# A graph network kernel: how many tiles the neighbour lists run ahead of the aggregation

## The chip, the cores and the metric

The kernel runs on one core of a Trainium2 chip. The metric is the device time of one execution in microseconds (us). Time before the change: 1045.78 us, the median of 3 runs (1044.35 to 1049.6).

## The reference, cut to what matters

Four graph layers run one after the other on 4096 nodes with 256 features each; `adj` is a sparse symmetric 0/1 matrix with its diagonal set. After each layer the result is added to its input and normalised over the features.

```python
# layer 0: mean over the neighbours, as a dense product
mask = (adj > 0); deg = sum(mask, axis=1)
agg = mask @ x / maximum(deg, 1)
x1 = layernorm(x + relu(concat(x @ W_self + b_self, agg @ W_nb + b_nb) @ W_comb + b_comb))
# layer 1: 8 heads, scores Q.K of the neighbours only, hard maximum, sum of the picked V
# layer 2: one head, softmax over the neighbours only
# layer 3: one feature summed over the neighbours (dense), a projection, relu
```

Layers 1 and 2 need for each node only the rows of its neighbours, of which there are few (at most 15 besides itself). So the kernel makes for each node a list of its neighbours, and these two layers gather rows by such lists.

## The kernel before, in words

Nodes are handled in T = 32 tiles of P = 128. The program has a first stage (layer 0 and the lists), layer 1, layer 2 and layer 3. The change touches only the first stage. In it each engine runs its own program, written out in a fixed order, and the engines meet at semaphores.

**GpSimd (POOL)** loads the 32 adjacency tiles (`load(t)`, L293, a transfer that converts int32 to fp8). Load t may start when tile t-4 has been packed (`words_done`). All tiles stay in SBUF. After the loads POOL waits until the nodes are ranked (`ranked` at 2), then `make_table` issues 32 scatters (L314) that sort the lists by their length in DRAM, waits for them and reads the table back (L318). Then `clear` waits for the end of the aggregation (`agg_done` at 32), sets two regions to zero (L323, L324), waits for VectorE's own clearing (`cleared` at 2) and for the last stores of layer 0 (`st_out`), and only then starts layer 1's gathers (L1136).

**TensorE (PE)** runs over the tiles `a`. Tile a is 32 matmuls (L495), c = 0 to 31, of the adjacency with the prepared rows, 512 columns each. Between them other work is placed by the value of c: at c = 2 `turn(a-2)` transposes a finished tile (L451, waits for `x1_ready`, which ScalarE gives), at c = 6 `project(a-2)` (L462 to L464), at c = 12 `own(a)` (L445, L446), and at c = 4 the first `pack(t)` of this tile (L422: 32 narrow matmuls that pack the neighbour bits of tile t into words). Where a tile has two packs, the second stands at c = 16. `pack(t)` waits for `words_taken` at t: VectorE must have begun list t-1 and copied its words, because there is a single bank for words. A tile starts only when VectorE has finished `y` of the tile before the last (`y_ready` at a-1).

**VectorE (DVE)** runs over the same `a`: first `post(a-1)` (L724 to L739: relu, residual and moments of the aggregated tile a-1), then `lists(t)` for each t in `packs_of(a)` (L675 to L667: twice 16 largest keys, with the decoding between). When all lists are made, `classes()` (L742 to L756) follows in the iteration `LISTED`, and `ranks()` (L760 to L779) after the `post` of the iteration `LISTED + 1`; TensorE's `count()` (L468, L469) stands between these two, in tile LISTED + 1 at c = 8. At the end DVE clears a region (L805). Layer 1 on DVE begins with L1320 and L1324, and its first product with gathered rows is L1334.

**ScalarE (ACT)** runs over the same `a` too: `high(a-1)` (L526), `turned(a-2)` (L530), `normalize(a-1)` (L536 to L552, gives `x1_ready`), `projections(a-2)` (L557, L558).

**SyncE (SP)** loads the tiles' own rows (L351) and stores each finished tile (L356, L357); it goes on to layer 1's weights (L1118) when all stores have landed.

Which list belongs to which aggregated tile is said by one function, `ahead(a)`: `packs_of(a)` is the range from `ahead(a-1)` up to `ahead(a)`. Before the change tiles 6, 12, 18 and 24 have two lists, the others one, and the last list (31) belongs to tile 26; tiles 27 to 31 have none.

Of the kernel before, what the change touches and what calls it, by code (L numbers as in the profile page):

```python
# [29 lines left out]
T = N // P  # L30
# [102 lines left out]
def build_program(nc, dram, out):  # L133

    with ExitStack() as ctx:
# [137 lines left out]

        def ahead(a):

            return min(T, a + 2 + a // 6)

        def packs_of(a):
            return range(ahead(a - 1) if a else 1, ahead(a))

        LISTED = min(a for a in range(T) if ahead(a) == T)

        def rows(ap, t):
# [1716 lines left out]
```

## Time and profile before

| | |
|---|---|
| median of 3 runs | 1045.78 us |
| profiled execution, its own time | 1049.03 us |
| its span, first to last instruction | 1047.2 us |
| busy share of the span | PE 77%, DVE 66%, POOL 42%, ACT 32% |
| mean granted TensorE clock | 0.896 |
| the first stage, up to the first gather of layer 1 | 431.5 us |

The span is one execution recorded on the chip. Busy shares are averages over four layers of different kinds; for this change only the first stage and its end count. A matmul's end is modelled in the profile, so a busy PE isn't PE at its peak. An idle time in square brackets is what the engine sat idle before the row, with what ended it.

### The profile page before, as it was taken

How to read it: one execution, taken by the hardware profiler on the slowest of the kernel's cores; microseconds unless marked ns; L12 is line 12 of the kernel's file. 1: busy time of each engine (PE TensorE's matmuls, PEld its weight loads, DVE VectorE, ACT ScalarE, POOL GpSimd, SP SyncE). 2: the span in 40 equal slices, each digit the busy share in tenths (PEclk: the TensorE clock that was granted, in tenths of full speed). 3: DMA queues.
4: the chain of work that ended last, by engine and by line, in shares of the span. 5: the costliest groups of instructions: out<-in, count | busy, mean ns of one | idle time of the engine just before them, and what ended most of it. 6: DMA issues, size and time to landing. Idle time of an engine off the chain costs nothing. (4 is left out here: it accounts for less than half of the span.)

```text
span 1047.2 us, 14762 instructions
## 1 busy us (share of the span) xinstructions
PE 801.8 (77%) x4416; PEld 530.0 (51%) x4416; DVE 692.3 (66%) x2178; ACT 338.7 (32%) x938; POOL 435.6 (42%) x436
## 2 busy tenths in 40 slices
PE   6979999999999997227787889845666677643884
PEld 5735555555555453116665667624444445432763
DVE  4687778888888833367888899804654556741475
ACT  0513333234332343000112223324443444421375
POOL 1400000000000066777777777257777777730000
PEclk9989999999999998559899999967888988986987
DMA  8666787867873132556888989543479644415012
GB/s 282 68 71 114 120 136 119 135 129 126 128 128 87 62 114 90 152 168 197 243 267 270 279 296 299 171 144 115 120 140 178 162 133 151 137 50 183 1 66 95
DMA packets 77950, 155.15 MB, mean 148 GB/s; under 512 B 13041, under 2 KB 41715, under 8 KB 77872
## 3 DMA queue, kind: packets, MB, share of 16 engines
q0 software_dynamic: 31200, 95.35, 43.8%
q1 hardware_dynamic: 46672, 58.87, 16.3%
q8 instruction: 35, 0.57, 0.2%
q14 instruction: 43, 0.35, 0.1%
HBM read 184.28 MB, written 34.77 MB: 209 GB/s over the span
## 5 line engine op out<-in xcount | busy, mean ns | idle before, releaser
L495 PE MATMUL ps<-s_region,s_adj 128*128 128x512 f16 x1024 | 244.2, 382 | 0.0
L1136 POOL DMA_INDIRECT s_region<-x,s_region x143 | 150.2, 1050 | 69.4 <-issue 42.4
L495 PEld LDWEIGHTS ps<-s_region,s_adj 128*128 128x128 fp8e4 x1024 | 98.4, 98 | 115.3 <-issue 20.4
L1490 PE MATMUL ps<-s_region,s_cf 128*128 128x256 f32 x350 | 104.0, 457 | 63.5 <-ACT s_region L1522 63.5
L1136 POOL DMA_INDIRECT s_region<-rows,s_region x133 | 133.6, 1004 | 43.4 <-issue 40.3
L1548 DVE CUSTOM_DVE_ANT_0 ps<-s_region 128x256 f32<-128x256 f32 x175 | 69.0, 457 | 104.3 <-DMA s_region<-x,s_region 103.9
L293 POOL DMA_DIRECT2D s_adj<-in_adj_tiles x32 | 17.4, 543 | 263.2 <-PE ps L422 233.5
L1490 PEld LDWEIGHTS ps<-s_region,s_cf 128*128 128x128 f32 x350 | 75.9, 228 | 90.3 <-ACT s_region L1522 62.7
L1522 ACT ACTIVATE s_region<-s_region 128x256 f32<-128x256 f32 x175 | 73.3, 496 | 1.0
L1226 PE MATMUL ps<-s_region,s_cf 128*128 128x256 f32 x266 | 68.6, 412 | 0.0
L1334 DVE TENSOR_TENSOR s_region<-s_region,ps 128x1280 f32<-128x1280 f32 (+8 forms) x24 | 39.1, 1631 | 39.0 <-DMA s_region<-rows,s_region 36.8
L1226 PEld LDWEIGHTS ps<-s_region,s_cf 128*128 128x128 f32 x266 | 55.9, 210 | 9.3
L536 ACT ACTIVATE s_stat<-s_stat 128x1 f32<-128x1 f32 x32 | 6.5, 203 | 151.6 <-DVE s_stat L739 151.6
L1759 PE MATMUL ps<-s_weights,s_region 128*128 128x256 f32 x128 | 40.7, 447 | 11.2 <-ACT s_region L1806 10.6
L1502 PE MATMUL ps<-s_weights,s_region 128*128 128x256 f32 x128 | 36.5, 408 | 15.1 <-ACT s_region L1526 15.1
L1136 POOL DMA_INDIRECT s_adj<-rows,s_region x42 | 42.2, 1004 | 12.8 <-issue 12.5
L526 ACT ACTIVATE s_region<-ps,s_rdeg 128x256 f32<-128x256 f32 x32 | 15.2, 474 | 76.8 <-issue 62.5
L1396 DVE TENSOR_TENSOR s_region<-s_region,ps 128x1280 f32<-128x1280 f32 (+8 forms) x24 | 39.2, 1632 | 0.8
L1455 POOL DMA_INDIRECT yst<-s_region x32 | 32.9, 1028 | 15.8 <-issue 7.9
L1377 DVE TENSOR_REDUCE s_region<-s_region 128x40 f32<-128x1280 f32 (+8 forms) x24 | 38.7, 1614 | 0.1
L1296 ACT ACTIVATE s_comb<-ps 128x256 f32<-128x256 f32 x32 | 12.3, 384 | 78.6 <-PE ps L1234 74.2
L1224 PE MATMUL ps<-s_region,s_cf 128*128 128x256 f32 x48 | 17.1, 439 | 26.8 <-DVE s_region L1396 26.7
(243 smaller groups left out, 1588.3 us busy)
## 6 DMA issues: line engine op xcount, KB each, us to landing
s_adj<-in_adj_tiles POOLq DMA_DIRECT2D x38, 512.0 KB, 8.7
rows<-s_region SPq DMA_DIRECT2D x32, 264.0 KB, 2.5
s_region<-in_xx SPq DMA_DIRECT2D x32, 256.0 KB, 5.5
rows<-s_region SPq DMA_DIRECT2D x32, 256.0 KB, 3.2
s_region<-yst SPq DMA_DIRECT2D x4, 1032.0 KB, 9.2
s_adj<-in_xT SPq DMA_DIRECT2D x4, 1024.0 KB, 9.2
x<-s_comb SPq DMA_DIRECT2D x32, 128.0 KB, 4.2
q<-s_weights SPq DMA_DIRECT2D x32, 128.0 KB, 4.5
```

Source lines behind the costliest of these rows:

```text
L495: mm = pe.matmul(BANK_A[a % 2], adj8[:, a, c, :], xp[:, c, :], start=(c == 0), stop=(c == T - 1))
L1136: pool.indirect_dma_start(out=out_ap, out_offset=None, in_=src, in_offset=bass.IndirectOffsetOnAxis(ap=idx, axis=0), bounds_check=last, oo ...
L1226: mm = pe.matmul(bank, ident, block[:, k, D:2 * D], start=False, stop=(k == CAPS[t]))
L1334: dve.tensor_tensor(keys, keys, q, ALU.mult).then_inc(S["multiplied"], 1)
L1377: front(dve.tensor_reduce(lg3, block[:, :, 0:D].rearrange("p s (h n) -> p s h n", n=HD), AX.X, ALU.add))
L1396: dve.tensor_tensor(values, values, pk3.rearrange("p s (h o) -> p s h o", o=1).to_broadcast([P, n, H, HD]), ALU.mult).then_inc(S["picked"], 1)
L1455: pool.indirect_dma_start(out=yst, out_offset=bass.IndirectOffsetOnAxis(ap=tabw[:, t, 2 * SLOTS:2 * SLOTS + 1], axis=0), in_=y2[t % YB], i ...
L1490: mm = pe.matmul(bank, ident, block[:, k, :], start=(k == 0), stop=(k == CAPS[t]))
L1502: mm = pe.matmul(ps[:, 2, 0:D], turnt[:, k * P:(k + 1) * P], both2[k], start=(k == 0), stop=(k == KD - 1))
L1522: act.activation(block[:, k, :], block[:, k, :], ACT.Copy, scale=p[:, k:k + 1]).then_inc(S["weighed"], 1)
L1548: ins = dve.tensor_tensor_reduce(spare, block[:, k, :], qb[t % LANES], 1.0, 0.0, ALU.mult, ALU.add, lg[t % 2][:, k:k + 1])
L1759: mm = pe.matmul(bank, x3T[v][:, k * P:(k + 1) * P], w3s[:, k, :], start=(k == 0), stop=(k == KD - 1))
```

## The change

One line: `ahead(a)` grows by one more tile after each three tiles instead of each six.

```diff
         def ahead(a):
 
-            return min(T, a + 2 + a // 6)
+            return min(T, a + 2 + a // 3)
 
         def packs_of(a):
             return range(ahead(a - 1) if a else 1, ahead(a))
```

All that uses `ahead` moves with it, on TensorE (the packs), on VectorE (the lists, `classes`, `ranks`) and through `LISTED` (`count`). Tiles with two lists are now 3, 6, 9, 12, 15, 18 and 21, list 31 belongs to tile 23 (`LISTED`), and tiles 24 to 31 have none. No instruction is added or removed.

## Rows read from the trace of the kernel before

**Rows 1.** Windows: busy us (count) of each engine, clock, DMA share.
```profile
core 0: us, PE busy (x) PEld busy (x) DVE busy (x) ACT busy (x) POOL busy (x), PEclk, DMA share, GB/s
76.00:84.00 8.00, 8.00 (x51) 4.04 (x52) 6.56 (x23) 1.83 (x7) 0.53 (x1) 0.61 0.52 47
100.00:300.00 200.00, 198.22 (x1505) 108.39 (x1504) 159.42 (x547) 68.19 (x218) 11.15 (x21) 1.00 0.80 129
```

**Rows 2.** Waits of VectorE, 89.9 to 356 us: us in total, times, longest.
```profile
DVE s_region L724 <- ACT s_region L526: 3.4, 3, 1.4
```

**Rows 3.** Timeline of VectorE, 150 to 175 us: start, duration.
```profile
151.90 0.17 DVE L675 TENSOR_REDUCE s_stat<-ps 128x1 f32<-128x32 f32 x1
...
158.62 0.48 DVE L724 SCALAR_TENSOR_TENSOR s_region<-ps,s_rdlow,s_region 128x256 f32<-128x256 f32 x1
...
161.30 0.17 DVE L675 TENSOR_REDUCE s_stat<-ps 128x1 f32<-128x32 f32 x1
...
168.69 0.48 DVE L724 SCALAR_TENSOR_TENSOR s_region<-ps,s_rdlow,s_region 128x256 f32<-128x256 f32 x1
```

**Rows 4.** Timeline of TensorE: own (L446) of tiles 3, 6, 7, 28, 31.
```profile
95.31 0.27 PE L446 MATMUL ps<-s_region 128*128 128x256 bf16 x1
...
127.49 0.27 PE L446 MATMUL ps<-s_region 128*128 128x256 bf16 x1
...
139.01 0.27 PE L446 MATMUL ps<-s_region 128*128 128x256 bf16 x1
...
371.29 0.27 PE L446 MATMUL ps<-s_region 128*128 128x256 bf16 x1
...
401.07 0.27 PE L446 MATMUL ps<-s_region 128*128 128x256 bf16 x1
```

**Rows 5.** Timeline of TensorE, two stalls for ScalarE's `x1_ready`.
```profile
75.85 0.69 PE L451 MATMUL ps<-s_cf,s_region 128*128 128x128 f32 x2 [3.00 <-ACT s_region L552]
...
366.02 0.44 PE L451 MATMUL ps<-s_cf,s_region 128*128 128x128 f32 x2 [1.55 <-ACT s_region L552]
```

**Rows 6.** Timeline of VectorE, 355 to 372 us: last list, classes, post(26).
```profile
355.87 0.43 DVE L667 MAX8 s_listf<-s_region 128x8 f32<-128x256 f32 x1
...
360.16 0.40 DVE L755 TENSOR_SCALAR s_region<-s_listf 128x480 f32<-128x480 f32 x1
...
360.56 0.48 DVE L724 SCALAR_TENSOR_TENSOR s_region<-ps,s_rdlow,s_region 128x256 f32<-128x256 f32 x1
```

**Rows 7.** Timeline of GpSimd from the ranks to the first gather.
```profile
369.60 1.72 POOL L310 DMA_DIRECT2D rows<-s_listf  x1 [58.12 <-DVEq L781]
...
421.54 5.22 POOL L323 MEMSET s_adj<- 128x6144 f32 x1 [5.25 <-DMA s_region<-table]
426.70 3.77 POOL L324 MEMSET s_region<- 128x4096 f32 x1
431.49 1.10 POOL L1136 DMA_INDIRECT s_region<-rows,s_region  x1 [1.02 <-issue]
```

**Rows 8.** Timeline of all engines, 404 to 432 us: the end of layer 0.
```profile
406.77 1.03 PE L495 MATMUL ps<-s_region,s_adj 128*128 128x512 f16 x4
...
410.80 0.15 DVE L737 TENSOR_SCALAR s_stat<-s_stat 128x1 f32<-128x1 f32 x1
410.99 0.16 DVE L739 RECIPROCAL s_stat<-s_stat 128x1 f32<-128x1 f32 x1
...
413.85 0.69 PE L451 MATMUL ps<-s_cf,s_region 128*128 128x128 f32 x2 [6.05 <-ACT s_region L552]
...
420.16 0.43 SPq L357 DMA_DIRECT2D rows<-s_region  x1
421.52 5.50 DVE L1320 TENSOR_SCALAR s_listf<-s_region,s_beb 128x480 f32<-128x480 f32 x1 [6.09 <-DMA s_region<-table]
...
423.85 0.39 SPq L1118 DMA_DIRECT2D s_weights<-in_WQ  x1
```

**Rows 9.** Timeline of VectorE, 415 to 520 us: the first product of layer 1.
```profile
453.39 4.42 DVE L1334 TENSOR_TENSOR s_region<-s_region,ps 128x4096 f32<-128x4096 f32 x1 [22.65 <-DMA s_region<-rows,s_region]
```

## Prediction

> **What bounds the kernel now.** I read the windows first, then VectorE's waits, then both engines' timelines, and last the hand-over to layer 1. In the windows [rows 1] the middle of the first stage looks like TensorE's: from 100 to 300 us it is busy 198.22 of 200 us, VectorE only 159.42. The reader should see that this is misleading. The waits [rows 2] say that from 89.9 us to the last list VectorE waited for another engine 3 times, for 3.4 us in all. The rest of its idle time is the short pause behind each small instruction that the next one depends on. So VectorE too is fully taken: its program just has holes. The two engines run almost level.
>
> Their paces come from the timelines. On VectorE [rows 3] an even list takes 158.62 - 151.90 = 6.72 us, a post 161.30 - 158.62 = 2.68, an odd list 168.69 - 161.30 = 7.39; a list is 7.06 on average. On TensorE [rows 4] tiles 3 to 6 take (127.49 - 95.31) / 3 = 10.73 us each with one pack. Tile 6 to 7 holds two packs and takes 11.52, of which part is a short stall, so I count a second pack as 0.8. Tiles without a pack take (401.07 - 371.29) / 3 = 9.93.
>
> What hands over to layer 1 is the latest of three chains into POOL's first gather at 431.49 [rows 7]. (1) The table: ranks done 369.6, scatters, read-back, then two memsets from 421.54, the later of which ends at 430.47. (2) The aggregation ends at 406.77 + 1.03 = 407.80. (3) Behind it the last tile's post, normalisation, projection and store run; SP, which waits for the same last stores as POOL, goes on at 423.85 [rows 8], 16.05 us after the aggregation's end. Now chain (1) decides. Chain (3) has 431.49 - 423.85 = 7.6 us of slack.
>
> **The change, part by part.** No work is added. All 32 packs, lists and posts remain, as do all transfers; only their order moves.
>
> *A three-tile round.* Before, six tiles carry 7 lists: VectorE needs 6 x 2.68 + 7 x 7.06 = 65.5 us and TensorE 6 x 10.73 + 0.8 = 65.2. The two are balanced to 0.3 us. After, three tiles carry 4 lists: VectorE needs 3 x 2.68 + 4 x 7.06 = 36.3 us, TensorE 3 x 10.73 + 0.8 = 33.0. VectorE is now 3.3 us longer per round, and TensorE can't run ahead: the second pack at c = 16 waits until list t-1 has been begun, and the turn of the tile two later waits for a post that stands behind two lists (I get a stall of about 1.4 us at the first and 1.6 at the second place). The pace of a tile goes from 10.9 to 12.1 us while lists are being made, and later only the difference of a tile without a pack, 10.9 - 9.93, comes back for each of three tiles.
>
> *Where VectorE ends its lists.* It works without a break from the end of list 3, since the first doubled tile (3) comes at once. Against before, three posts (of tiles 23, 24, 25) are no longer ahead of the last list: 3 x 2.68 = 8.0 us. The three waits of rows 2 vanish: 3.3. The last list then ends at 355.87 + 0.43 - 11.3 = 345.0 us instead of 356.3 [rows 6].
>
> *Where TensorE ends.* The hand-over around classes, count and ranks is the same code in the same order, and there TensorE waited for VectorE (the 1.55 us at 366.02, [rows 5]). So own of tile 25 now stands where own of tile 28 stood, 11.3 us sooner: 371.29 - 11.3 = 360.0. From there six tiles without a pack are left instead of three: 6 x 9.93 = 59.6. Own of tile 31 comes at 419.6 instead of 401.07. The aggregation ends 18.5 us later, at 426.3. Check by pace: tiles 3 to 25 take (360.0 - 95.31) / 22 = 12.03 us, as the round says.
>
> *The table.* Ranks are 11.3 us sooner, so the table is back at 421.54 - 11.3 = 410.2, before the aggregation's end. The scatters lie under TensorE's last tiles and cost nothing. If that cover were gone, the chain from 369.6 to 421.5 would again be the last to end, which is today's state. What POOL waits for is now `agg_done`, with the store chain behind it. POOL's loads, the own-row loads and the stores pass nothing new in their queues; a list comes each 9.1 us instead of 9.3, so the DMA share of 0.80 [rows 1] rises by some 3% and stays below full. I put that at nothing: bounds are 0 and, were a load ever late, the round's TensorE reserve of 3.3 us hides it.
>
> *Chain (3), moved.* 426.3 + 16.05 = 442.4. Something is laid on top of it: POOL's two memsets (5.22 and 3.77 us) now begin at 426.3, at the same time as the last post. Before, they began with DVE's L1320, a TENSOR_SCALAR of 480 elements that took 5.50 us [rows 8], while one of the same shape (L755) took 0.40 [rows 6]: it ended just as POOL's first memset did. The last post has such a TENSOR_SCALAR too (L737), 3.0 us behind the aggregation's end; held until the first memset ends, it comes about 2.2 us late. Bounds: 0, if so small an instruction isn't held, and about 6, if the RECIPROCAL behind it is held by the second memset as well. L737 is the same kind as L1320, RECIPROCAL isn't, so I take 2.2. The skill's page "SBUF — State Buffer" (Trainium skill, section "Who interferes with whom") says that a tensor_scalar in its two-port mode and a GpSimd instruction exclude each other for the whole instruction. By that rule the term is 2.2 us and without it 0; the trace agrees, with its 5.50 against 0.40.
>
> *Sum.* First gather: 426.3 + 16.05 + 2.2 = 444.5 us against 431.49, +13.0. Layer 1 starts on gathered rows: DVE's first product waited 22.65 us for them [rows 9], so the delay passes on whole. Against the profiled execution: 1049.03 + 13.0 = 1062.0. That execution was 3.25 us above the median of the runs; carried over, 1045.78 + 13.0 = 1058.8 us.
>
> **The rivals.**
>
> *TensorE bounds the stage, and the table arrives sooner (other side).* If TensorE really has no room and VectorE does, the order of lists costs nothing: the aggregation ends at 407.80 as before, the table is there at 410.2, and chain (3) lets the gathers go at 423.85, which is -7.6 us: 1038.2 us. For it speaks the 198.22 of 200 us in rows 1, against it rows 2. It decides from a slip of the aggregation's end below 2.4 us, without any hold of the last post. [...] Chance 0.06.
>
> *The slip is swallowed.* The end slips, but by less than 10.6 us, or layer 1 gives the delay back. The former would need VectorE to be some 8 us quicker over 28 lists, the latter that gathers don't start layer 1, against rows 9. Half of the slip, 9 us, would give 9 + 16.05 + 2.2 + 407.8 - 431.5 = +3.6: 1049.4 us. Chance 0.08.
>
> *TensorE's clock falls at the new stalls.* After a stall of 3.00 us at 75.85 the stretch to 84 us had a granted clock of 0.61, between the two levels of 1.2 and 2.4 GHz; after one of 1.55 us at 366.02 nothing slowed visibly [rows 5]. A stretch of 8 us at 0.61 loses 3.1 us. Once a round it fits the 3.3 us that TensorE waits anyway; at both stalls of a round it overshoots by 2 x 3.1 - 3.3 = 2.9, in six rounds 17 us: 1076 us. The new stalls are of the shorter kind. Chance 0.08.
>
> *The last post is held twice:* +3.7 on the forecast, 1062.5 us; inside the forecast's own range.
>
> **How the numbers follow.** The forecast, slower by 13 us (10.8 without the hold, 16.7 with the double hold, and 2 us either way for VectorE's pace), has 0.78; its own range is 1054 to 1065. Faster by the first rival 0.06, within 0.5% (5.2 us, about what a measurement of this kernel can tell from no change) by the second 0.08, slower by forecast and clock 0.86. The range of 8 in 10 reaches part of the way to the second and the third rival: 1051 to 1068.
>
> **What the profile after would show.** L446 of tile 25 at about 360 and of tile 31 at about 420; VectorE's last L667 near 345 without a wait for ScalarE before; stalls of one to two us on TensorE before the packs at c = 16 and the turns, two a round; granted clock 1.00 throughout; POOL's read-back done near 410 and then an idle wait for TensorE before L323 near 426; L737 of the last post at the end of that memset; the first gather at 442 to 448. I am wrong if VectorE shows waits for ScalarE in the doubled rounds, if TensorE's last tile ends before 415, or if layer 1's later part is shorter than before.

## The result, and the profile after

The changed kernel takes 1056.44 us (median of 4 runs, 1055.4 to 1057.21) against 1046.64 us (4 runs of the kernel before, 1044.35 to 1049.6; the 1045.78 us given further up is the median of the first three of them). The ratio is 1.0098, with a 95% interval of 1.0073 to 1.0124: 9.8 us slower. The forecast was 13.0 us slower, 1058.8 us, in a range of 1051 to 1068.

The windows of the profile after show first what looks like the opposite of the cause (columns as in [rows 1]):

```profile
core 0: us, PE busy (x) PEld busy (x) DVE busy (x) ACT busy (x) POOL busy (x), PEclk, DMA share, GB/s
100.00:300.00 200.00, 187.72 (x1432) 100.77 (x1431) 161.91 (x552) 60.17 (x194) 11.62 (x22) 0.98 0.82 124
...
168.00:176.00 8.00, 6.66 (x54) 3.38 (x53) 6.66 (x25) 0.86 (x2) 0.66 (x2) 0.87 0.97 146
```

TensorE fell from 198.22 to 187.72 us of 200, and VectorE rose only from 159.42 to 161.91. Whoever reads busy shares alone sees two engines with room. The waits say more. First VectorE's, from 89.9 to 344 us (us in total, times, longest us), all of which are its own short pauses; the wait of [rows 2] for ScalarE is gone:

```profile
DVE s_listf L663 <- DVE s_region L712: 4.9, 28, 0.2
DVE s_stat L663 <- DVE s_region L684: 3.6, 14, 0.3
DVE s_region L665 <- DVE s_listf L663: 0.5, 1, 0.5
DVE s_region L709 <- DVE s_region L704: 0.5, 1, 0.5
```

Then TensorE's waits, 85 to 426 us:

```profile
PE ps L422 <- DVEq L686: 10.0, 11, 1.7
PE ps L451 <- ACT s_region L552: 6.5, 6, 1.6
PE ps L469 <- DVEq L747: 0.9, 1, 0.9
```

L422 is the pack, which waits for `words_taken` (L686). L451 is the turn, which waits for a post that stood behind two lists. In a round the second pack waits some 1.3 us (1.69 once), the first pack of the tile before it often some 0.35, and the turn 1.17; the 1.6 in the list is the turn behind `classes`, at 354.17. One doubled iteration on VectorE's timeline, post, list, list, post without a gap ([rows 3] has the single one):

```profile
125.63 0.48 DVE L724 SCALAR_TENSOR_TENSOR s_region<-ps,s_rdlow,s_region 128x256 f32<-128x256 f32 x1
128.31 0.17 DVE L675 TENSOR_REDUCE s_stat<-ps 128x1 f32<-128x32 f32 x1
135.12 0.19 DVE L675 TENSOR_REDUCE s_stat<-ps 128x1 f32<-128x32 f32 x1
142.53 0.48 DVE L724 SCALAR_TENSOR_TENSOR s_region<-ps,s_rdlow,s_region 128x256 f32<-128x256 f32 x1
```

TensorE's own (L446) of tiles 3, 25 and 31, to be held against [rows 4]:

```profile
94.77 0.27 PE L446 MATMUL ps<-s_region 128*128 128x256 bf16 x1
...
359.44 0.27 PE L446 MATMUL ps<-s_region 128*128 128x256 bf16 x1
...
419.00 0.27 PE L446 MATMUL ps<-s_region 128*128 128x256 bf16 x1
```

Tiles 3 to 25 take (359.44 - 94.77) / 22 = 12.03 us each, tiles 25 to 31 (419.00 - 359.44) / 6 = 9.93. VectorE's last list and the post behind the classes ([rows 6]):

```profile
344.02 0.43 DVE L667 MAX8 s_listf<-s_region 128x8 f32<-128x256 f32 x1
348.30 0.40 DVE L755 TENSOR_SCALAR s_region<-s_listf 128x480 f32<-128x480 f32 x1
348.71 0.48 DVE L724 SCALAR_TENSOR_TENSOR s_region<-ps,s_rdlow,s_region 128x256 f32<-128x256 f32 x1
```

GpSimd from the ranks to the first gather ([rows 7]). The table's read-back is issued at 402.80 (at 414.53 before, where it landed 7.0 us later), and then GpSimd waits 21.28 us for TensorE before it may clear:

```profile
357.75 1.72 POOL L310 DMA_DIRECT2D rows<-s_listf  x1 [60.84 <-DVEq L781]
402.80 1.76 POOL L318 DMA_DIRECT2D s_region<-table  x1 [2.26 <-issue]
425.85 5.22 POOL L323 MEMSET s_adj<- 128x6144 f32 x1 [21.28 <-PE ps L495]
431.01 3.51 POOL L324 MEMSET s_region<- 128x4096 f32 x1
441.45 1.10 POOL L1136 DMA_INDIRECT s_region<-rows,s_region  x1 [6.93 <-issue]
```

The end of layer 0 on all engines, 418 to 455 us ([rows 8]):

```profile
424.70 1.03 PE L495 MATMUL ps<-s_region,s_adj 128*128 128x512 f16 x4
...
428.73 0.15 DVE L737 TENSOR_SCALAR s_stat<-s_stat 128x1 f32<-128x1 f32 x1
428.92 0.16 DVE L739 RECIPROCAL s_stat<-s_stat 128x1 f32<-128x1 f32 x1
...
438.05 0.43 SPq L357 DMA_DIRECT2D rows<-s_region  x1
441.36 0.39 SPq L1118 DMA_DIRECT2D s_weights<-in_WQ  x1
```

The aggregation ends at 424.70 + 1.03 = 425.73. SP and GpSimd go on together, 15.6 and 15.7 us later. L737 and L739 run inside GpSimd's memset (425.85 to 431.07) and take their usual 0.15 and 0.16 us. The first product of layer 1 ([rows 9]) comes 9.9 us later than before:

```profile
463.31 4.42 DVE L1334 TENSOR_TENSOR s_region<-s_region,ps 128x4096 f32<-128x4096 f32 x1 [27.23 <-DMA s_region<-rows,s_region]
```

Executions differ by up to some 7 us in when tile 3 comes (own of tile 3 stands at 95.31 before, at 94.77 after, and between 88.4 and 94.3 in the runs below). Part of it is TensorE's clock: in the kernel before the granted clock was 0.61 from 76 to 84 us ([rows 1]), in the kernel before with early memsets 1.00, though TensorE had been busy 5.0 of the 8 us ahead of it in both; there tile 3 comes at 90.29. For comparisons inside the first stage all times are therefore counted from own of tile 3. Worked out that way from L446, the last L495 and GpSimd's first L1136 of each profile:

| kernel | aggregation ends, us from own of tile 3 | first gather, us from own of tile 3 | gather behind the aggregation's end | time, median (kernel before, run beside it) | ratio to before, 95% interval |
|---|---|---|---|---|---|
| before (6) | 312.5 | 336.2 | 23.7 | 1046.6 | |
| after (3) | 331.0 | 346.7 | 15.7 | 1056.4 (1046.6) | 1.0098 [1.0073, 1.0124] |
| fives | 319.0 | 334.7 | 15.8 | 1044.8 (1045.1) | 0.9997 [0.9981, 1.0013] |
| eights | 311.0 | 344.5 | 33.5 | 1055.3 (1044.9) | 1.0094 [1.0070, 1.0117] |
| twos | 351.3 | 366.4 | 15.1 | 1078.7 (1044.9) | 1.0319 [1.0294, 1.0345] |
| before, memsets early | 312.5 | 330.6 | 18.1 | 1038.9 (1045.1) | 0.9948 [0.9925, 0.9970] |
| after, memsets early | 331.0 | 346.7 | 15.6 | 1057.3 (1045.1) | 1.0112 [1.0084, 1.0140] |
| fives, memsets early | 319.5 | 335.3 | 15.8 | 1042.3 (1044.8) | 0.9977 [0.9961, 0.9993] |
| after, second pack at c = 28 | 333.1 | 348.8 | 15.7 | 1056.5 (1045.1) | 1.0105 [1.0078, 1.0132] |
| after, short lists | 306.7 | 322.5 | 15.8 | 1027.8 (1044.8) | 0.9844 [0.9827, 0.9861] |
| before, short lists | 306.7 | 328.8 | 22.0 | 1034.4 (1044.8) | 0.9899 [0.9881, 0.9918] |
| after, two columns | 331.3 | 349.3 | 18.0 | 1059.3 (1044.8) | 1.0146 [1.0125, 1.0167] |

The last column but two shows which chain decides. Where it reads 15.1 to 15.8, the stores behind the last tile do. Where it is longer, the table and the memsets do, except in the last row: there the stores themselves come late. Two rows need care. With twos, tile 2 has two lists already, so part of the slip lies ahead of own of tile 3; and in the row "second pack at c = 28" tile 3 comes early, as its experiment shows.

### The profile page after: what moved, and what is told of

It is laid out like the page before. It is cut to its first block and busy times, and to the rows that moved or that the text cites. A ratio compares the mean times of both kernels' runs of the same rounds, so it can differ in the third digit from the quotient of the medians.

```text
span 1055.4 us, 14764 instructions
## 1 busy us (share of the span) xinstructions
PE 807.8 (77%) x4415; PEld 530.4 (50%) x4416; DVE 686.8 (65%) x2178; ACT 338.5 (32%) x938; POOL 433.5 (41%) x436
## 5 line engine op out<-in xcount | busy, mean ns | idle before, releaser
L495 PE MATMUL ps<-s_region,s_adj 128*128 128x512 f16 x1024 | 244.9, 382 | 0.0
L1136 POOL DMA_INDIRECT s_region<-x,s_region x143 | 149.1, 1042 | 69.3 <-issue 42.4
L495 PEld LDWEIGHTS ps<-s_region,s_adj 128*128 128x128 fp8e4 x1024 | 98.6, 98 | 116.4 <-issue 21.8
L1136 POOL DMA_INDIRECT s_region<-rows,s_region x133 | 133.2, 1001 | 49.3 <-issue 45.3
L1490 PE MATMUL ps<-s_region,s_cf 128*128 128x256 f32 x350 | 105.5, 462 | 60.4 <-ACT s_region L1522 60.4
L1226 PE MATMUL ps<-s_region,s_cf 128*128 128x256 f32 x266 | 66.8, 404 | 0.0
L724 DVE SCALAR_TENSOR_TENSOR s_region<-ps,s_rdlow,s_region 128x256 f32<-128x256 f32 x32 | 15.5, 484 | 50.4 <-ACT s_region L526 49.4
L1502 PE MATMUL ps<-s_weights,s_region 128*128 128x256 f32 x128 | 36.3, 406 | 15.1 <-ACT s_region L1526 15.1
L1136 POOL DMA_INDIRECT s_adj<-rows,s_region x42 | 42.0, 1001 | 12.8 <-issue 12.5
L422 PEld LDWEIGHTS ps<-s_packb,s_adj 128*128 128x128 fp8e4 x1024 | 29.5, 96 | 24.3 <-issue 20.4
L422 PE MATMUL ps<-s_packb,s_adj 128*128 128x9 bf16 x1024 | 30.3, 167 | 13.5 <-DVEq L686 13.5
```

What stands on the lines that cost most here:

```text
L422: mm = pe.matmul(BANK_W[:, c * WC:(c + 1) * WC], adj8[:, t, c, :], packb[:, :], start=True, stop=True)
L495: mm = pe.matmul(BANK_A[a % 2], adj8[:, a, c, :], xp[:, c, :], start=(c == 0), stop=(c == T - 1))
L1136: pool.indirect_dma_start(out=out_ap, out_offset=None, in_=src, in_offset=bass.IndirectOffsetOnAxis(ap=idx, axis=0), bounds_check=last, oo ...
L1226: mm = pe.matmul(bank, ident, block[:, k, D:2 * D], start=False, stop=(k == CAPS[t]))
L1490: mm = pe.matmul(bank, ident, block[:, k, :], start=(k == 0), stop=(k == CAPS[t]))
L1502: mm = pe.matmul(ps[:, 2, 0:D], turnt[:, k * P:(k + 1) * P], both2[k], start=(k == 0), stop=(k == KD - 1))
```

## The experiments

**Is VectorE's time the bound?** The direct test makes VectorE's list shorter and leaves the order alone, in the changed kernel and in the kernel before. The second selection keeps only the first 8 of 16 entries, so neighbours beyond eight are left out of the computation (layers 1 and 2 then work on these lists too, so only the first stage is compared with the kernels that have full lists). The list tile is set to zero once at the start, since half of it is no longer written. The edit in the list:

```diff
-                top16(listf[:, t, :], key[1], key[0])
+                st.wait(alone=True)
+                st(dve.max(listf[:, t, 0:8], key[1]))
+                st.wait()
```

> The changed kernel with shorter list work on VectorE: the second selection of 16 keeps only the first 8, so neighbours beyond eight are left out (about 1.1 us less per list). Theory (VectorE sets the pace): a round needs 3 x 2.68 + 4 x 5.93 = 31.8 us on VectorE, less than TensorE's 33.0; the stalls go, the aggregation ends near 402 to 404, about 23 us sooner than in the changed kernel, and the first gather comes near 418 to 419. In the first stage it is then ahead of the kernel before. Rival (the order of packs on TensorE costs by itself): the aggregation ends within 8 us of 425.7.

> The kernel before with the same shorter list work. Theory: both engines had been level, so only the few stalls go: the aggregation ends near 402 to 404 as in the other kernel with short lists, the ranks are ready near 363, the table chain still decides and the first gather comes near 425, some 6 us later than with the pace of the change. With short lists the change is thus a gain of 5 to 7 us in the first stage. Rival (the change costs by its order alone): with short lists the pace of the change still loses about 10 us.

A list became shorter by 1.2 to 1.3 us: VectorE starts the two lists of a doubled tile at 118.63 and 124.15 and the post behind them at 130.34, so they take 5.52 and 6.19 us, against 6.81 and 7.41 in the changed kernel. With short lists the aggregation ends at 306.7 us from own of tile 3 in both kernels, to 0.1 us, 24.3 us sooner than in the changed kernel (expected 23): once VectorE has room, the order of the packs costs TensorE nothing. In their windows TensorE is fully busy (first the pace of the change, then the pace of before):

```profile
100.00:300.00 200.00, 200.00 (x1572) 110.47 (x1571) 157.06 (x545) 69.96 (x223) 11.14 (x21) 1.00 0.82 132
```

```profile
100.00:300.00 200.00, 200.00 (x1487) 109.20 (x1486) 142.97 (x491) 68.93 (x219) 11.10 (x21) 1.00 0.83 131
```

And the sign turns: with short lists the pace of the change is faster, 1027.8 against 1034.4 us, as the first gather is (322.5 against 328.8, 6.3 us sooner where 5 to 7 were expected). The table comes sooner, and now nothing is paid for it. GpSimd's timeline shows it: with the pace of before it waits for the table (5.17 us, for the read-back) before it clears, with the pace of the change it waits for TensorE.

```profile
408.39 5.22 POOL L323 MEMSET s_adj<- 128x6144 f32 x1 [5.17 <-DMA s_region<-table]
...
418.34 1.10 POOL L1139 DMA_INDIRECT s_region<-rows,s_region  x1 [1.02 <-issue]
```

```profile
395.27 5.22 POOL L323 MEMSET s_adj<- 128x6144 f32 x1 [23.02 <-PE ps L495]
...
410.91 1.10 POOL L1139 DMA_INDIRECT s_region<-rows,s_region  x1 [6.96 <-issue]
```

**Or is it TensorE's wait for the single bank of words?** The second pack of a doubled tile moves from c = 16 to c = 28.

```diff
-                    if c == 16 and packs and (len(packs) == 2 or a == 0):
+                    if c == 28 and packs and (len(packs) == 2 or a == 0):
```

> The changed kernel with the second pack of a doubled tile at c = 28 instead of c = 16. Theory (VectorE's continuous work is the bound, the wait at the second pack only shows it): the stall at the second pack goes, others grow, the aggregation still ends within 1 us of 425.7; 1056.4. Rival (the wait of TensorE at c = 16 for the single bank of words is itself the cost): the seven stalls there, about 10 us in all, are saved and the kernel comes back to 1047 to 1050.

(The edit moves the only pack of tile 0 too.) The kernel gained nothing: 1056.5 us. TensorE's waits stay at the same sum, 17.3 us against 17.4. I had expected the waits at the second packs to go; they stayed, and the packs now wait in 7 places instead of 11, 11.9 us in all instead of 10.0, and the turns less (us in total, times, longest us):

```profile
PE ps L422 <- DVEq L686: 11.9, 7, 1.8
PE ps L451 <- ACT s_region L552: 5.1, 4, 1.6
PE ps L468 <- DVEq L747: 0.3, 1, 0.3
```

The table has the aggregation's end 2.2 us later than in the changed kernel, and I had expected it within 1 us. The difference lies ahead of the stretch that is compared. VectorE begins list 4 at 92.03 in the changed kernel, 2.74 us before own of tile 3 (94.77), but at 90.64 here, together with own of tile 3 (90.62). The changed kernel first, then this one:

```profile
92.03 0.17 DVE L675 TENSOR_REDUCE s_stat<-ps 128x1 f32<-128x32 f32 x1
```

```profile
90.64 0.17 DVE L675 TENSOR_REDUCE s_stat<-ps 128x1 f32<-128x32 f32 x1
```

TensorE got there sooner and then had to wait for VectorE all the same (1.73 us at the second pack of tile 3, where the changed kernel doesn't wait). Counted from VectorE's list 4 the aggregation ends at 333.1 us, against 333.7 in the changed kernel: within 1 us. So the wait at the second pack shows the loss and isn't its cause, and this run is a second sign that VectorE sets the pace.

**Does the loss follow the round's arithmetic?** Other paces, on both sides of the kernel before.

```diff
-            return min(T, a + 2 + a // 6)
+            return min(T, a + 2 + a // 5)     # fives; a // 8: eights; a // 2: twos
```

> The lead grows by one tile after each five tiles. Theory (VectorE's time per round sets TensorE's pace): a round of five tiles and six lists needs 5 x 2.68 + 6 x 7.06 = 55.8 us on VectorE and 5 x 10.73 + 0.8 = 54.5 us on TensorE; the last list ends one post and some waits sooner (about 4 us), the aggregation ends about 5 us later (near 413), the table is back near 417 and the gathers start near 429 instead of 431.5: about 2 us faster than the kernel before, 1044. Rival (what costs is the early lead itself, in proportion to it): a quarter to a third of the loss of the change, 1049 to 1050.

> The lead grows by one tile after each eight tiles, the other direction from the change. Theory (two chains meet at the first gather): now TensorE is the longer in a round (8 x 10.73 + 0.8 = 86.6 against 8 x 2.68 + 9 x 7.06 = 85.0 us), its stalls shrink and the aggregation ends 0 to 3 us sooner than before, but the last list belongs to tile 27 and the ranks come about 8 us later; the table chain decides, the first gather comes 8 us later: 1053. Rival (only the aggregation's end counts, the slower the lead the better): 1043 to 1045.

> The lead grows by one tile after each two tiles. Theory: a round of two tiles and three lists needs 26.5 us on VectorE and 22.3 on TensorE; list 31 belongs to tile 20 and ends six posts (16.1 us) and the 3.3 us of waits sooner; from own of tile 22 at 371.3 - 19.4 nine tiles of 9.93 follow; the aggregation ends 40 us later than before, the first gather 32 us later: 1077. Rival (the loss grows with the number of doubled tiles, 7 against 10): 15 us, 1060.

Against before the aggregation's end moves by +6.5 us with fives (expected +5), +18.5 with threes (expected 18.5), +38.8 with twos (expected 40) and -1.5 with eights (expected 0 to -3). With twos, counted from own of tile 2, it moves by 40.2. The first gather moves by -1.4 (expected -2), +10.5, +30.2 (expected +32; 31.5 from own of tile 2) and +8.3 (expected +8). In the whole time the rivals missed: fives take 1044.8 us (a loss in proportion to the early lead wanted 1049 to 1050), twos 1078.7 (in proportion to the doubled tiles 1060), eights 1055.3 ("slower is better" 1043 to 1045). For the aggregation's end alone the first three paces don't part the theory from a fixed price for each doubled tile: fives have one more than before, threes three, twos six, and the slip is 6.2 to 6.7 us for each. By VectorE's arithmetic each costs 9.93 - 2.68 = 7.25 us, less the 3.3 us of waits that vanish once, so 18.5 us for threes and 40.2 for twos, and a fixed price fits these about as well. It is the eights, one doubled tile less and only 1.5 us sooner instead of more than 6, and above all the short lists, that rule out the fixed price. Fives are not to be told from before in the whole time. With eights it is the table that is late (ranks at 376.94), and GpSimd's timeline looks as it did before the change:

```profile
376.94 1.72 POOL L310 DMA_DIRECT2D rows<-s_listf  x1 [57.34 <-DVEq L781]
421.82 1.76 POOL L318 DMA_DIRECT2D s_region<-table  x1 [2.25 <-issue]
428.73 5.22 POOL L323 MEMSET s_adj<- 128x6144 f32 x1 [5.15 <-DMA s_region<-table]
```

**Which chain decides the first gather?** GpSimd's two memsets stand between the arrival of the table and the gathers, though they need only the end of the aggregation. They move in front of the wait for the read-back:

```diff
             pool.dma_start(tabw[:, 0:T, :], table.rearrange("(t p) n -> p t n", p=P)).then_inc(s["tab_in"], 16)
+            pool.wait_ge(s["agg_done"], T)
+            pool.memset(adj8[:, T - SPARED:T, :, :].rearrange("p t c i -> p (t c i)").bitcast(F32), 0.0)
+            pool.memset(carve(CLEAR, CLEAR), 0.0).then_inc(s["cleared"], 1)
             pool.wait_ge(s["tab_in"], 32)
 
         def clear(pool):
-            pool.wait_ge(s["agg_done"], T)
-            pool.memset(adj8[:, T - SPARED:T, :, :].rearrange("p t c i -> p (t c i)").bitcast(F32), 0.0)
-            pool.memset(carve(CLEAR, CLEAR), 0.0).then_inc(s["cleared"], 1)
```

> The kernel before, with GpSimd's two memsets placed between the issue of the table's read-back and the wait for it. Theory (in the kernel before, table, then 9 us of memsets, then gathers is the chain that ends last, and the store chain has 7.6 us of slack): the memsets run from about 416 to 425.3, the first gather comes near 425.5, 6 us sooner: 1040.5. Rival (the end of the aggregation or the stores decide in the kernel before too): no change, 1046.5.

> The changed kernel with the same move of the two memsets. Theory (after the change the aggregation's end and the store chain behind it decide, and the table is long there): nothing moves, first gather near 441.5, 1056.4. Rival (memsets and table still decide in part): 2 to 6 us faster than the changed kernel.

> A lead that grows after each five tiles, with the early memsets. Theory: the store chain decides (gathers near 429), the memsets no longer count: 1044, as with fives alone, and 3 to 4 us behind the kernel before with the early memsets. Rival (the two gains add up): 1038.

In the kernel before, the first gather comes 5.6 us sooner and the time falls to 1038.9 us, ratio 0.9948 [0.9925, 0.9970]. This version beats both kernels. In the changed kernel the same edit moves nothing (346.7 both times; 1057.3 us against 1056.4), nor does it move the first gather with fives (335.3 against 334.7). Their time, 1042.3 us, lies between the 1044 that I expected and the rival's 1038, 2.5 us below fives alone with intervals that overlap; the trace is of an execution of 1046.3 us, the longest of 12, so whether the shorter ones had an earlier gather is open. One edit, two answers: the table chain decided before the change, the stores behind the aggregation decide after it. The memsets now fill the time of the read-back:

```profile
409.50 1.76 POOL L318 DMA_DIRECT2D s_region<-table  x1 [2.26 <-issue]
411.25 5.24 POOL L320 MEMSET s_adj<- 128x6144 f32 x1
416.40 3.53 POOL L321 MEMSET s_region<- 128x4096 f32 x1
420.92 1.10 POOL L1136 DMA_INDIRECT s_region<-rows,s_region  x1 [0.98 <-POOL s_region L321]
```

**The term that was wrong: is the last post held by GpSimd's memset?** In the changed kernel it wasn't. The same addition of epsilon on two columns (mean and variance) instead of one. The results go to new columns (`WIDE2[u]`, of which `w` is now the second), so the place of the output changes with its width:

```diff
-                st(dve.tensor_scalar(w, MV[u][:, 1:2], EPS, None, ALU.add))
+                st(dve.tensor_scalar(WIDE2[u], MV[u], EPS, None, ALU.add))
```

> The changed kernel with the addition of epsilon in each post done on two columns instead of one. The term I had wrong by 2.2 us: that TENSOR_SCALAR was not held by GpSimd's memset. If what decides is that its operand is one element wide, the two-column form of the last post is held until the first memset ends, comes 2.2 us late, and the first gather with it, near 443.6: 1058.5. If GpSimd's memset had been begun too late or small instructions are never held, nothing changes: 1056.4.

```profile
424.26 5.22 POOL L324 MEMSET s_adj<- 128x6144 f32 x1 [21.27 <-PE ps L496]
...
427.14 2.36 DVE L738 TENSOR_SCALAR s_stat<-s_stat 128x2 f32<-128x2 f32 x1
429.42 3.53 POOL L325 MEMSET s_region<- 128x4096 f32 x1
429.53 0.16 DVE L740 RECIPROCAL s_stat<-s_stat 128x1 f32<-128x1 f32 x1
```

With two columns it takes 2.36 us and ends with the memset (424.26 + 5.22 = 429.48); with one it took 0.15 inside the memset. The first gather comes 18.0 us behind the aggregation's end instead of 15.7. RECIPROCAL on one column isn't held in either. Another TENSOR_SCALAR of two columns, with its output in another tile, speaks for the width and not the place. It is one of the kernel before. It stands beside GpSimd's second memset (426.70 to 430.47) and ends with it, while the nine of this line together took 1.26 us in the changed kernel, with no memset beside them:

```profile
427.06 3.44 DVE L1324 TENSOR_SCALAR s_listf<-s_absent,s_beb 128x2 f32<-128x2 f32 x1
```

## Why the prediction was right, step by step

*The three-tile round* was right. Tiles took 12.03 us, as forecast, VectorE's waits for another engine were gone, and TensorE's stalls were of the forecast kind: 1.34 us at a second pack (forecast 1.4), 1.17 at a turn (forecast 1.6), and some 0.35 at the pack of the tile before, which I hadn't foreseen. That VectorE's time is the cause is shown by the short lists: with 1.2 to 1.3 us less per list the pace of the change costs TensorE nothing.

*Where the engines end* was right: last list at 344.45 (forecast 345.0), own of tile 25 at 359.4 (360.0), of tile 31 at 419.0 (419.6), the aggregation 18.5 us later from own of tile 3 (18.5) and at 425.7 (426.3).

*The table* was right: with the 7.0 us that the read-back took before it lands near 409.8, 16 us before the aggregation's end, GpSimd waited 21.28 us for TensorE, and early memsets changed nothing there.

*Chain (3)* was right in its length, 15.7 us against 16.05, and wrong in the term laid on top. I had taken 2.2 us for L737 held by GpSimd's memset. It measured 0. I had noticed that L1320 is the same operation but gave no weight to its 480 elements against one; the bound of 0 in the text was the true value. The rows of before had a TENSOR_SCALAR of 128x2 that was held (L1324, 3.44 us), and none of one column beside a memset. Without the term the sum is 10.8 us, and the measured shift of the first gather from own of tile 3 is 10.5; the runs say 9.8.

*The Trainium skill's rule* ("SBUF — State Buffer", section "Who interferes with whom") held for L1320 and for two columns, but it speaks of a tensor_scalar in its two-port mode, and I applied it without asking whether an instruction of one element enters that mode. The trace's 0.15 us says that this one behaves as if it doesn't.

*TensorE's clock.* I expected a granted clock of 1.00 throughout. It wasn't: it was 0.79 from 172 to 180 us and 0.82 from 212 to 220, behind the stalls of 1.34 and 1.33 us at the second packs of two of the seven rounds. As the rival's own working said, one such stretch in a round fits in the time that TensorE waits anyway: in both rounds the turn that follows didn't wait, and tiles 3 to 25 kept their 12.03 us. The rival's case, a loss at both stalls of every round, didn't come. *The first rival*, TensorE as the bound, is refuted by the short lists and by the 10 us of waits for L686. *The second*, a swallowed slip, is refuted by the gather and product times.

## What to carry to other kernels

An engine whose waits for other engines add up to almost nothing is full, whatever its busy share says: here, before the change, VectorE showed 80% and TensorE 99%, and the 80% was the bound as soon as its share of a round grew by 3 us. Where two engines run level, doing work of the fuller one sooner delays the other at once and gives back only when that work has run out. And before work is moved to make one chain sooner, look at what the next chain behind it is worth: here 7.6 us of slack stood against a slip of 18.5, while reordering two memsets inside the late chain gained 6 us of 1045 and cost nothing.

## What the runs showed of the hardware that was not expected

- A TENSOR_SCALAR of 128x1 f32 ran in 0.15 us inside a GpSimd memset; the same with 128x2 took 2.36 us and ended with the memset, and another of 128x2 (L1324, before) took 3.44 us and ended with one. RECIPROCAL on 128x1 took 0.16 us inside one.
- VectorE's own MEMSET of 128x4096 f32 (L805) took 3.47 us both with no GpSimd memset beside it (before) and with one beside it (after).
- Stalls of TensorE of 1.3 us were followed by a lowered granted clock in some places (0.79 over 172 to 180 us, 0.82 over 212 to 220) and not in others: near 137, 246 (here 1.69 us), 283 and 319 us the clock stayed at 1.00 in the changed kernel. The length of the stall alone doesn't tell which.
